# Third layer of a graph network: target products between the sum's products, register offsets read four at a time

## The chip, the cores and the metric

The kernel runs on one core of a Trainium2 chip. The metric is the device time of one execution in microseconds. The engines are TensorE (PE; its weight loads are listed as PEld), VectorE (DVE), ScalarE (ACT), GpSimd (POOL) and SyncE (SP), which only issues DMAs here.

## The reference

Four graph layers follow each other over 2048 nodes of 64 features and 65536 edges (`src`, `dst`, sorted by `dst`), each with a residual and a layer norm. Cut to the two layers that the change touches:

```python
# second layer: attention over edges, 8 heads of 8
m      = leaky_relu(xl[src] + xr[dst] + edge_attr @ W_e.T, 0.2)
logits = einsum('ehc,hc->eh', m, att[0])
ex     = exp(logits - segment_max(logits, dst)[dst])
agg    = segment_sum(ex / (segment_sum(ex, dst)[dst]) * xl[src], dst)
h      = relu(layer_norm(agg + bias + x) * gamma + beta)
# third layer: a two-layer network per edge, mean over a node's edges
e      = concatenate([x[src], x[dst]], axis=1)
m      = relu(e @ W1 + b1) @ W2 + b2
out    = segment_sum(m, dst) / maximum(count(dst), 1)
```

## The kernel before

The edges are cut into tiles of 128, and four tiles (G = 4) make a step. With tiles that straddle two blocks of nodes counted twice there are 132 steps (NQ). A tile's target nodes lie in one block of 128 nodes, whose offset in the tables is a number that the kernel computes itself (`slotB`). TensorE therefore reads the offsets into registers (`bring_places`, L522 to L527) and uses them as addresses.

Three loops run over these steps, each unrolled by four (`steps`, L271: the first four steps are written out, the rest is a hardware loop of four steps a turn, `s` being the place in the turn). Every engine has its own program, and semaphores (`done`, L265) set the order between them.

**First pass of the second layer, "l1"** (`step1` on TensorE L735, on VectorE L1302). For three of a step's four tiles GpSimd gathers the source rows from DRAM by indirect DMA (L475). For the fourth, "near", TensorE makes them: VectorE writes the marks of the sources (`onehot_S`, L1242, in two halves of 8 blocks each), and `take_near` (L549) multiplies the marks of all 16 blocks with three bf16 parts of the table, 48 products of 64 columns at L556. `take1` (L717) waits for the step's edge attributes, transposes them (L721) into the upper part of the bank `ga`, does the near products, multiplies the attributes with their weight (L724, fp32) and adds the target rows, 4 tiles x 3 parts at register addresses (L729), from the marks of the targets (`onehot_T`, L1233). ScalarE copies the transposed attributes out (L931) and the near rows (L876). VectorE adds the gathered rows (L1308), which frees the bank, and does the rest up to the logits. SyncE stores each step's rows for the second pass and loads the attributes three steps ahead (L373 to L388).

**Second pass of the second layer, "l1b"** (`step1b`, L784 and L1400). VectorE makes a step's marks (L1255) and its weighted rows (L1404), and TensorE adds them up with four fp32 products at register addresses (L780).

**Third layer, "l2"** (`step2`, L820 and L1440). TensorE's order in step q is: near products of step q+1, target products of step q+1 (`take_targets`, L539, 12 of 128 columns at L545), transpose of its near rows (L808), the four fp32 sum products of step q (`sum_rows`, L561, at L566), then the projection of the near rows (L812), which completes the bank of step q+1. VectorE then adds the gathered rows (L1444), ScalarE applies the relu (L983, L984), and only then may the sum products of that step run. VectorE also makes the marks: those of the sum (L1255), half of the near marks, the target marks (L1239) and the other half.

In all three loops `places_of` (L531) reads the offsets: at place 0 of each turn it reads 20 of them, those of five steps. In l2 this read stands between the near and the target products.

Of the kernel before, what the change touches and what calls it, by code (L numbers as in the profile page):

```python
# [11 lines left out]
ACT = mybir.ActivationFunctionType  # L12
# [25 lines left out]
NIX = 3  # L38

# [27 lines left out]
def build(nc, io, out):  # L67
    ctx = ExitStack()
    with ctx:
# [426 lines left out]
        def _(pe):  # L496
# [32 lines left out]
            known = {}  # L529
# [9 lines left out]
            def take_targets(layer, q, s, used, places):  # L539

                done(pe, f"{layer}_ohT", q)
                done(pe, used, q - SLOTS)
                for j in range(G):
                    for part in range(3):
                        last = pe.matmul(ga[s % SLOTS][:, j * HID:(j + 1) * HID],  # L545
                                         ohT[s % SLOTS][:, j * P:(j + 1) * P],
                                         tab3[:, part, bass.ds(places[j], HID)], start=part == 0, stop=part == 2)
# [12 lines left out]

            def sum_rows(layer, q, s, rhs, width, wait_rows, places):  # L561

                wait_rows()
                done(pe, f"{layer}_oh", q)
                for j in range(G):
                    last = pe.matmul(acc[:, bass.ds(places[j], width)], oh[s % SLOTS][:, j, :], rhs(s, j),  # L566
                                     start=False, stop=True, skip_group_check=True)
                last.then_inc(S(f"{layer}_sum"), 1)

# [147 lines left out]
            def take1(q, s, i, places):  # L717
                pe.wait_ge(S(f"l1_attr{s}"), i * (16 * G) + 16 * G)
                done(pe, "l1_z", q - SLOTS)
                pe.nop(nofuse=True)  # L720
                pe.transpose(ga[s % SLOTS][0:G * ED, 2 * P:3 * P], atr[s][:, :], ident[:, :]).then_inc(S("l1_tr"), 1)  # L721
                take_near("l1", q, s, lambda part, b: tab3[:, part, b * P:b * P + C])
# [4 lines left out]
                for j in range(G):  # L727
                    for part in range(3):
                        last = pe.matmul(ga[s % SLOTS][:, j * C:(j + 1) * C],  # L729
                                         ohT[s % SLOTS][:, j * P:(j + 1) * P],  # L730
                                         tab3[:, part, C:NB * P][:, bass.ds(places[j], C)],
                                         start=False, stop=j == G - 1 and part == 2, skip_group_check=True)
                last.then_inc(S("l1_ga"), 1)
# [4 lines left out]
            take1(0, 0, 0, bring_places(0, 1))  # L738
# [45 lines left out]
            def step1b(q, s, i):  # L784
                sum1b(q, s, places_of(q, s)[0])
# [28 lines left out]
            wait_next("tables_made")  # L814
            near2(0, 0)
            take_targets("l2", 0, 0, "l2_relu", bring_places(0, 1))
# [38 lines left out]
        def _(act):  # L855
# [9 lines left out]
            def bring_ids(layer, q, s):  # L865

                for name in {"l1": ("ohT", "ohS"), "l2": ("ohT", "ohS"), "l3": ("ohS",)}[layer]:
                    done(act, f"{layer}_{name}", q - GS if name == "ohT" else 2 * (q - GS) + 1)
# [59 lines left out]
            def attrs(q, s, i):  # L928
                done(act, "l1_tr", q)
                done(act, "l1_ga", q - SLOTS)  # L930
                act.activation(atT[s % SLOTS][:, :], ga[s % SLOTS][0:G * ED, 2 * P:3 * P], ACT.Copy).then_inc(S("l1_atT"), 1)  # L931
# [77 lines left out]
        def _(v):  # L1009
# [232 lines left out]
            def onehot_S(layer, q, s, i, half):  # L1242

                if half == 0:
# [3 lines left out]
                part = slice(half * NB // 2, (half + 1) * NB // 2)  # L1248
                v.tensor_tensor(ohS[s % SLOTS][:, part, :], ids[:, None, :].to_broadcast([P, NB // 2, P]),  # L1249
# [246 lines left out]
```

## Time and profile before

| | us |
|---|---|
| median of 3 runs (2024.72 to 2042.11) | 2024.97 |
| the profiled execution | 2025.34 |
| its span, first to last instruction | 2023.6 |
| TensorE busy, and its share | 1603.8, 79% |
| VectorE busy | 1256.7, 62% |
| GpSimd busy | 835.1, 41% |

The profile is of one execution. Its groups of instructions are listed by line of the kernel and by engine; times of a single instruction are in ns. An instruction's idle time is that of its engine just before it, put down to what ended it; "issue" means that nothing in the profile was waited for. PEclk is the share of the full TensorE clock of 2.4 GHz that was granted. A line with PEldq is the instruction queue of TensorE: register work, branches, waits.

### The profile page before, as it was taken

To read this page: it belongs to the slowest core of one execution; us is meant where nothing else is said; L and a number is where in the kernel's file an instruction comes from. 1 tells how busy PE (TensorE), PEld (TensorE's weight loads), DVE (VectorE), ACT (ScalarE), POOL (GpSimd) and SP (SyncE) were. 2 spreads that over 40 slices of the span, in tenths; PEclk is the share of its full clock that TensorE was granted. 3 is DMA by queue.
4 is the path that set the end of the run, shared out by engine and by line. 5 is a ranking of instruction groups with operands and counts; after the bars stand their busy time and mean duration, and the time that the engine had idled before them with its cause. 6 is when DMAs were issued, how large, how long until landed. Compare 5 with 4: busy or idle time off the path is not lost.

```text
span 2023.6 us, 61951 instructions
## 1 busy us (share of the span) xinstructions
PE 1603.8 (79%) x20545; PEld 1258.8 (62%) x20546; DVE 1256.7 (62%) x2252; ACT 397.8 (20%) x1103; POOL 835.1 (41%) x807
## 2 busy tenths in 40 slices
PE   4566679688888888887177736999999999999866
PEld 2344423267776767776177735878787878787723
DVE  7766654477777777778888865555455555555512
ACT  0355510011111111112121111222222222222200
POOL 0000000077777777773000006666566665666200
PEclk7655579879889989888599967999899998999987
DMA  1000034045444544443033317222222222223310
GB/s 34 1 0 0 0 144 193 24 98 107 105 107 106 108 106 107 108 109 74 0 109 114 109 31 305 72 72 72 72 68 71 72 71 69 72 72 71 116 26 11
DMA packets 207696, 162.11 MB, mean 80 GB/s; under 512 B 121633, under 2 KB 192682, under 8 KB 205613
## 3 DMA queue, kind: packets, MB, share of 16 engines
q1 hardware_dynamic: 143437, 78.44, 13.4%
q0 software_dynamic: 25344, 38.98, 8.6%
q10 hardware_dynamic: 38880, 44.25, 8.4%
q8 instruction: 19, 0.31, 0.1%
q14 instruction: 16, 0.13, 0.0%
HBM read 123.73 MB, written 36.87 MB: 79 GB/s over the span
## 4 chain that ended last, share of the span: by engine, by line
PE 50%; DVE 18%; DMA 13%; issue 11%; POOL 3%; SPq 3%; ACT 2%; DVEq 1%; POOLq 0%; ACTq 0%
PE ps L556 11%; PE ps L545 9%; DMA adj<-xl_table,idx 8%; PE ps L566 8%; DMA xl_rows<-adj 3%; PE ps L677 3%; PE ps L661 3%; PE ps L812 3%; POOL adj L475 3%; PE ps L843 3%; DVE low L1197 3%; SPq L304 2%; PE ps L780 2%; PE ps L687 2%; DVE adj L1249 1%
## 5 line engine op out<-in xcount | busy, mean ns | idle before, releaser
L475 POOL DMA_INDIRECT adj<-a_table,idx x396 | 419.7, 1060 | 534.5 <-DMA a_table<-adj 275.3
L475 POOL DMA_INDIRECT adj<-xl_table,idx x396 | 410.9, 1038 | 520.2 <-DMA idx<-srcI 399.7
L556 PE MATMUL ps<-low,adj 128*128 128x64 bf16 x12768 | 468.8, 201 | 9.9 <-DVE adj L1249 9.9
L556 PEld LDWEIGHTS ps<-low,adj 128*128 128x128 bf16 x12768 | 439.5, 103 | 33.0 <-issue 7.7
L1249 DVE TENSOR_TENSOR adj<-low,adj 128x1024 bf16<-128x1024 f16 x536 | 366.7, 685 | 17.8 <-DMA low<-step_ids 17.7
L1444 DVE TENSOR_TENSOR low<-ps,adj 128x384 f32<-128x384 f32 x132 | 73.6, 558 | 317.2 <-PE ps L812 317.2
L545 PE MATMUL ps<-low 128*128 x1596 | 195.8, 237 | 37.6 <-DVE low L1239 36.9
L545 PEld LDWEIGHTS ps<-low 128*128 128x128 bf16 x1596 | 145.8, 102 | 74.5 <-issue 41.5
L661 PE MATMUL ps<-low 128*128 128x128 bf16 x768 | 108.9, 295 | 81.4 <-issue 59.6
L566 PE MATMUL ps<-low 128*128 128x128 f32 x1056 | 165.8, 305 | 0.0
L1255 DVE TENSOR_TENSOR low<-col_f,dstL 128x512 f32<-128x512 f32 x198 | 135.5, 684 | 29.9 <-PE ps L780 24.4
L566 PEld LDWEIGHTS ps<-low 128*128 128x128 f32 x1056 | 142.7, 210 | 16.2 <-issue 0.7
L661 PEld LDWEIGHTS ps<-low 128*128 128x128 bf16 x768 | 87.3, 114 | 102.9 <-issue 99.1
L1197 DVE TENSOR_TENSOR low<-low 128x2048 bf16<-128x2048 f16 x96 | 112.9, 1225 | 55.6 <-PE ps L661 55.4
L729 PEld LDWEIGHTS ps<-low 128*128 128x128 bf16 x1596 | 97.1, 100 | 73.7 <-issue 56.4
L729 PE MATMUL ps<-low 128*128 x1596 | 129.5, 201 | 5.3 <-DVE low L1239 4.9
L1308 DVE TENSOR_TENSOR low<-ps,adj 128x256 f32<-128x256 f32 x132 | 55.9, 424 | 110.9 <-DMA adj<-xl_table,idx 54.4
L983 ACT ACTIVATE low<-low 128x384 f32<-128x384 f32 x132 | 69.1, 524 | 272.3 <-DVE low L1444 272.3
L898 ACT ACTIVATE adj<-ps (+1 forms) x97 | 99.6, 1026 | 98.0 <-PE ps L661 64.1
L724 PE MATMUL ps<-web,low 64*128 64x256 f32 x266 | 102.8, 469 | 0.0
L721 PE MATMUL ps<-ident,adj 128*64 128x128 f32 x133 | 38.9, 293 | 73.6 <-DVE low L1308 38.1
L1239 DVE TENSOR_SCALAR low<-low,part_f 128x512 bf16<-128x512 bf16 x267 | 94.1, 352 | 0.1
(303 smaller groups left out, 1666.8 us busy)
## 6 DMA issues: line engine op xcount, KB each, us to landing
low<-step_ids ACTq DMA_DIRECT2D x270, 160.0 KB
xl_rows<-adj SPq DMA_DIRECT2D x132, 128.0 KB
adj<-xl_rows SPq DMA_DIRECT2D x132, 128.0 KB, 2.0
adjacency<-adj SPq DMA_DIRECT2D x8, 2048.0 KB, 7.8
adj<-adjacency SPq DMA_DIRECT2D x8, 2048.0 KB, 10.3
adj<-in_edge_attr_dram SPq DMA_DIRECT2D x540, 8.0 KB
adj<-xl_table,idx POOLq DMA_INDIRECT x396
adj<-a_table,idx POOLq DMA_INDIRECT x396
```

The costliest lines, as they stand in the source:

```text
L475: pool.indirect_dma_start(dst(r, j), None, table[:, :], bass.IndirectOffsetOnAxis(idx[u][:, r * G + j:r * G + j + 1], 0)) \
L545: last = pe.matmul(ga[s % SLOTS][:, j * HID:(j + 1) * HID], ohT[s % SLOTS][:, j * P:(j + 1) * P], tab3[:, part, bass.ds(places[j], HID)], ...
L556: last = pe.matmul(kv[s % SLOTS][:, 0:C], ohS[s % SLOTS][:, b, :], table(part, b), start=b == 0 and part == 0, stop=b == NB - 1 and part = ...
L566: last = pe.matmul(acc[:, bass.ds(places[j], width)], oh[s % SLOTS][:, j, :], rhs(s, j), start=False, stop=True, skip_group_check=True)
L661: last = pe.matmul(flat[:, bass.ds(slots[u * STA + r], P)], ohA[u][:, 2 * e, :, j], ohA[u][:, 2 * e + 1, :, j], start=False, stop=True, sk ...
L724: pe.matmul(ga[s % SLOTS][:, 0:G * C], atT[s % SLOTS][:, :], web[:, :, :].rearrange("p j c -> p (j c)"), start=True, stop=False, skip_grou ...
L729: last = pe.matmul(ga[s % SLOTS][:, j * C:(j + 1) * C], ohT[s % SLOTS][:, j * P:(j + 1) * P], tab3[:, part, C:NB * P][:, bass.ds(places[j] ...
L898: act.activation(rows_of[:, :, 0:PW * W8].rearrange("p i (w n) -> p w i n", n=W8), flat[:, bass.ds(src, PW * P)].rearrange("p (w i n) -> p ...
L1197: v.tensor_tensor(ohA[u], ids[:, :, None, :].to_broadcast([P, 4, P, GA]), kcolA[:, None, :, :].to_broadcast([P, 4, P, GA]), ALU.is_equal) \
L1239: v.tensor_scalar(o, ids, part_f[:, 0:1], None, ALU.is_equal) \
L1249: v.tensor_tensor(ohS[s % SLOTS][:, part, :], ids[:, None, :].to_broadcast([P, NB // 2, P]), node16[:, part, :], ALU.is_equal).then_inc(S( ...
L1255: v.tensor_tensor(bufs[s % len(bufs)][:, :, :], col_f[:, None, 0:P].to_broadcast([P, G, P]), dstL[:, bass.ds(q * G, G)][:, :, None].to_bro ...
```

## The change

- **l2 on TensorE.** The target products of step q+1 come tile by tile, three products each, and behind each tile's three stands one of the four sum products of step q. The transpose of the near rows stands behind the second sum product. The waits for the relu and for the sum's marks move in front of the first sum product.
- **Offsets.** `places_of` goes. l1 reads four offsets at the start of each `take1`, l1b four in each step, l2 four at the start of each step (eight at place 0, for this step and the next).
- **l1 on TensorE.** The attributes' product comes first, and the twelve target products stand between the near products, one behind each block but every fourth. The attributes are transposed one step earlier, at the end of a step, into banks 0 and 1 of PSUM instead of the upper part of `ga`.
- **Marks.** The near marks are made in four parts of 4 blocks (CUTS) instead of two of 8, and TensorE waits for each part. In l1 the target marks are made two steps ahead instead of one, and stand between the first two parts.

```diff
+CUTS = 4
-            def places_of(q, s):
-                if s == 0:
-                    turn = bring_places(q, GS + 1)
-                    for k in range(GS + 1):
-                        known[k] = turn[k * G:(k + 1) * G]
-                return known[s], known[s + 1]
...
+            def target(q, s, j, part, width, places, table, start, stop):
+                return pe.matmul(ga[s % SLOTS][:, j * width:(j + 1) * width], ohT[s % SLOTS][:, j * P:(j + 1) * P],
+                                 table[:, part, :][:, bass.ds(places[j], width)], start=start, stop=stop,
+                                 skip_group_check=True)
...
-            def take_near(layer, q, s, table):
+            def take_near(layer, q, s, table, between=None):
                 done(pe, f"{layer}_near", q - SLOTS)
                 for b in range(NB):
-                    if b % (NB // 2) == 0:
-                        done(pe, f"{layer}_ohS", 2 * q + b // (NB // 2))
+                    if b % (NB // CUTS) == 0:
+                        done(pe, f"{layer}_ohS", CUTS * q + b // (NB // CUTS))
                     for part in range(3):
                         last = pe.matmul(kv[s % SLOTS][:, 0:C], ohS[s % SLOTS][:, b, :],
...
+                    if between:
+                        between(b)
...
+            def turn_attrs(q, s, i):
                 pe.wait_ge(S(f"l1_attr{s}"), i * (16 * G) + 16 * G)
+                pe.nop(nofuse=True)
+                pe.transpose(ps[0:G * ED, s % SLOTS, 0:P], atr[s][:, :], ident[:, :]).then_inc(S("l1_tr"), 1)
+            def take1(q, s):
+                places = bring_places(q, 1)
                 done(pe, "l1_z", q - SLOTS)
...
+                def targets(b):
+                    if b % 4 < 3:
+                        last = target(q, s, b // 4, b % 4, C, places, tab3[:, :, C:NB * P], False, b == NB - 2)
...
             def step1(q, s, i):
-                take1(q + 1, (s + 1) % GS, i + (s + 1) // GS, places_of(q, s)[1])
+                take1(q + 1, (s + 1) % GS)
+                turn_attrs(q + 2, (s + 2) % GS, i + (s + 2) // GS)
...
             def step1b(q, s, i):
-                sum1b(q, s, places_of(q, s)[0])
+                sum1b(q, s, bring_places(q, 1))
...
             def step2(q, s, i):
+                if s == 0:
+                    both = bring_places(q, 2)
+                    known[0], known[1] = both[0:G], both[G:2 * G]
+                else:
+                    known[s + 1] = bring_places(q + 1, 1)
                 near2(q + 1, (s + 1) % GS)
-                here, there = places_of(q, s)
-                take_targets("l2", q + 1, (s + 1) % GS, "l2_relu", there)
-                turn_near2(q + 1, (s + 1) % GS)
-                sum_rows("l2", q, s, lambda s, j: pay[s % SLOTS][:, j, :], HID, lambda: done(pe, "l2_relu", q), here)
+                for j in range(G):
+                    targets2(q + 1, (s + 1) % GS, j, known[s + 1])
+                    if j == 0:
+                        done(pe, "l2_relu", q)
+                        done(pe, "l2_oh", q)
+                    last = pe.matmul(acc[:, bass.ds(known[s][j], HID)], oh[s % SLOTS][:, j, :], pay[s % SLOTS][:, j, :],
+                                     start=False, stop=True, skip_group_check=True)
+                    if j == 1:
+                        turn_near2(q + 1, (s + 1) % GS)
+                last.then_inc(S("l2_sum"), 1)
                 project_near2(q + 1, (s + 1) % GS)
...
-            def onehot_S(layer, q, s, i, half):
+            def onehot_S(layer, q, s, i, k):
...
+                def marks(k):
+                    onehot_S("l1", q + 2, (s + 2) % GS, i + (s + 2) // GS, k)
+                marks(0)
+                onehot_T("l1", q + 2, (s + 2) % GS, i + (s + 2) // GS, ("l1_ga",), idb[(s + 2) % GS][:, P:P + EC])
+                marks(1)
```

`targets2` is three calls of `target` for one tile, with the waits for the target marks and for the bank ahead of tile 0.

## Rows read from the trace of the kernel before

**Rows 1.** Busy time by stretch: us, then each engine's busy time (count), clock, DMA
```profile
core 0: us, PE busy (x) PEld busy (x) DVE busy (x) ACT busy (x) POOL busy (x), PEclk, DMA share, GB/s
430.00:930.00 500.00, 433.68 (x7841) 352.68 (x7842) 371.78 (x874) 61.72 (x249) 386.26 (x374) 0.90 0.49 107
1013.00:1165.00 152.00, 121.06 (x1040) 113.00 (x1041) 126.62 (x264) 29.95 (x133) 0.00 (x0) 1.00 0.38 111
1253.00:1907.00 654.00, 615.47 (x9072) 528.77 (x9072) 336.63 (x642) 151.31 (x511) 391.40 (x373) 0.92 0.29 75
```
**Rows 2.** L475 in l1: ns min/median/max, first and last start; then idle us, times
```profile
L475 POOL DMA_INDIRECT adj<-xl_table,idx x374: 940/947/1466, 429.9 to 929.3; - x187
  issue: 95.8, 314
  DVE low L1308: 10.1, 33
  DMA xl_rows<-adj: 8.2, 27
```
**Rows 3.** L524, the offset reads, in l1b, in l1 and in l2
```profile
L524 PEldq TENSOR_LOAD <-slotB x33: 1357/1359/1370, 1013.1 to 1162.0; - x33
...
L524 PEldq TENSOR_LOAD <-slotB x34: 342/1360/1549, 409.7 to 926.7; - x34
...
L524 PEldq FUSED_REGOPS  x32: 51/51/51, 1256.1 to 1891.0; - x32
```
**Rows 4.** Who waited for whom, 1013 to 1165: us in total, times, longest
```profile
PEld ps L780 <- issue: 38.7, 33, 1.4
...
DVE low L1255 <- PE ps L780: 24.4, 30, 1.0
```
**Rows 5.** The chain of waits in l2: start us, us, what
```profile
1271.26 1.50 PE ps L556 x48
1272.77 1.26 PE ps L545 x12
1274.03 0.17 PE ps L808
1274.20 1.15 PE ps L566 x8
1275.36 0.43 PE ps L812 x2
...
1276.59 0.48 issue
```
**Rows 6.** Instructions in order of time in l2: start, us, what [idle before]
```profile
1271.19 1.57 PE L556 MATMUL ps<-low,adj 128*128 128x64 bf16 x48
1272.32 0.26 ACT L984 ACTIVATE low<-ps 128x128 f32<-128x128 f32 x1
1277.08 0.69 DVE L1249 TENSOR_TENSOR adj<-low,adj 128x1024 bf16<-128x1024 f16 x1
1277.31 1.26 POOL L475 DMA_INDIRECT adj<-a_table,idx  x1 [0.94 <-DVE low L1444]
1277.68 0.35 DVE L1239 TENSOR_SCALAR low<-low,part_f 128x512 bf16<-128x512 bf16 x1
1278.44 1.61 PE L545 MATMUL ps<-low 128*128 x12 [1.16 <-DVE low L1239]
1280.13 0.94 POOL L475 DMA_INDIRECT adj<-a_table,idx  x1 [0.30 <-issue]
```
**Rows 7.** Busy time by stretch: one turn at full clock, one fall of it
```profile
1276.59:1295.96 19.37, 18.21 (x291) 15.41 (x288) 10.49 (x21) 4.74 (x17) 12.62 (x12) 1.00 0.30 74
...
1299.50:1306.30 6.80, 6.80 (x72) 6.29 (x72) 2.62 (x5) 1.19 (x4) 3.15 (x3) 0.50 0.21 54
```
**Rows 8.** The chain of waits, one turn later
```profile
1299.61 2.02 PE ps L566 x8
1301.64 0.72 PE ps L812 x2
1302.36 2.68 PE ps L556 x48
```
**Rows 9.** TensorE in order of time in l1
```profile
427.12 0.69 PE L556 MATMUL ps<-low,adj 128*128 128x64 bf16 x18
427.74 0.70 PE L724 MATMUL ps<-web,low 64*128 64x256 f32 x2
...
450.30 0.52 PE L729 MATMUL ps<-low 128*128 x12
450.65 0.28 PE L721 MATMUL ps<-ident,adj 128*64 128x128 f32 x1
450.77 1.56 PE L556 MATMUL ps<-low,adj 128*128 128x64 bf16 x48
...
829.28 1.36 PE L729 MATMUL ps<-low 128*128 x10
```

More of the change, by code:

```diff
@@ L558, in take_near @@
                                          stop=b == NB - 1 and part == 2, skip_group_check=True)
+                    if between:
+                        between(b)
                 last.then_inc(S(f"{layer}_near_ps"), 1)
[L561 to L568, printed above, removed]
             wait_next("begunA_made")
@@ L726, in take1 @@
                 done(pe, "l1_ohT", q)
[L727 to L733, printed above, removed]
+                def targets(b):
+                    if b % 4 < 3:
+                        last = target(q, s, b // 4, b % 4, C, places, tab3[:, :, C:NB * P], False, b == NB - 2)
+                        if b == NB - 2:
+                            last.then_inc(S("l1_ga"), 1)
+                take_near("l1", q, s, lambda part, b: tab3[:, part, b * P:b * P + C], targets)
             def step1(q, s, i):
-                take1(q + 1, (s + 1) % GS, i + (s + 1) // GS, places_of(q, s)[1])
+                take1(q + 1, (s + 1) % GS)
+                turn_attrs(q + 2, (s + 2) % GS, i + (s + 2) // GS)
             wait_next("tables_made")
-            take1(0, 0, 0, bring_places(0, 1))
+            for q in range(2):
+                turn_attrs(q, q, 0)
+            take1(0, 0)
             steps(pe, step1)
@@ L814, in _, with targets2 @@
             wait_next("tables_made")
+            known = {}
+            def targets2(q, s, j, places):
+                if j == 0:
+                    done(pe, "l2_ohT", q)
+                    done(pe, "l2_relu", q - SLOTS)
+                for part in range(3):
+                    target(q, s, j, part, HID, places, tab3, part == 0, part == 2)
             near2(0, 0)
-            take_targets("l2", 0, 0, "l2_relu", bring_places(0, 1))
+            places = bring_places(0, 1)
+            for j in range(G):
+                targets2(0, 0, j, places)
             turn_near2(0, 0)
@@ L867, in bring_ids @@
                 for name in {"l1": ("ohT", "ohS"), "l2": ("ohT", "ohS"), "l3": ("ohS",)}[layer]:
-                    done(act, f"{layer}_{name}", q - GS if name == "ohT" else 2 * (q - GS) + 1)
+                    done(act, f"{layer}_{name}", q - GS if name == "ohT" else CUTS * (q - GS) + CUTS - 1)
                 act.dma_start(idb[s % GS][:, :], ids_dram[bass.ds(q, 1), 0:P + EC].to_broadcast([P, P + EC])) \
@@ L1247, in onehot_S @@
                 ids = idb[s][:, 0:P].bitcast(F16)
[L1248 to L1249 removed]
+                part = slice(k * NB // CUTS, (k + 1) * NB // CUTS)
+                v.tensor_tensor(ohS[s % SLOTS][:, part, :], ids[:, None, :].to_broadcast([P, NB // CUTS, P]),
                                 node16[:, part, :], ALU.is_equal).then_inc(S(f"{layer}_ohS"), 1)
@@ L1318, in step1 @@
                     .then_inc(S("l1_wgt"), 1)
-            onehot_T("l1", 0, 0, 0, ("l1_ga",), idb[0][:, P:P + EC])
+                marks(3)
             for q in range(2):
-                for half in range(2):
-                    onehot_S("l1", q, q, 0, half)
+                onehot_T("l1", q, q, 0, ("l1_ga",), idb[q][:, P:P + EC])
+                for k in range(CUTS):
+                    onehot_S("l1", q, q, 0, k)
             steps(v, step1)
@@ L1446, in step2 @@
                 onehot("l2", q, oh, s)
-                onehot_S("l2", q + 2, (s + 2) % GS, i + (s + 2) // GS, 0)
-                onehot_T("l2", q + 2, (s + 2) % GS, i + (s + 2) // GS, ("l2_ga",), idb[(s + 2) % GS][:, P:P + EC])
-                onehot_S("l2", q + 2, (s + 2) % GS, i + (s + 2) // GS, 1)
+                for k in range(CUTS):
+                    onehot_S("l2", q + 2, (s + 2) % GS, i + (s + 2) // GS, k)
+                    if k == 0:
+                        onehot_T("l2", q + 2, (s + 2) % GS, i + (s + 2) // GS, ("l2_ga",),
+                                 idb[(s + 2) % GS][:, P:P + EC])
             for q in range(2):
-                for half in range(2):
-                    onehot_S("l2", q, q, 0, half)
+                for k in range(CUTS):
+                    onehot_S("l2", q, q, 0, k)
                 onehot_T("l2", q, q, 0, ("l2_ga",), idb[q][:, P:P + EC])
```

23 lines of the change are left out of this document (5 added, 18 removed).

## The prediction

> **What bounds the kernel now.** I read the table by stretches first, because the change touches three edge loops of 132 steps each and nothing else. They are the second layer's first pass (430 to 930 us), its second pass (1013 to 1165) and the third layer (1253 to 1907). In the first TensorE and GpSimd are both near 80% busy. In the third TensorE is busy 615 of 654 us and GpSimd 391 [rows 1].
>
> *First pass, "l1".* GpSimd issues 374 gathers between 429.9 and 929.3 us, so one every 499.4/373 = 1.339 us. Its idle time is 0.3 us ahead of each (95.8 us over 314 in the largest part) and nothing longer [rows 2]. It never waits in earnest: three gathers a step make 4.02 us, and this loop goes at GpSimd's pace. A gather at its shortest costs 0.94 + 0.30 us, or 3.73 a step, so some 0.29 us a step are delays within the gathers.
>
> *Second pass, "l1b".* The offset reads (L524) start 33 times from 1013.1 to 1162.0, one per four steps: 148.9/32 = 4.65 us [rows 3]. One read of 20 offsets takes 1.36 us. TensorE's weight queue stands idle 38.7 us over 33 times with nothing to wait for but its own issue, VectorE waits 24.4 us on TensorE's sum, and the clock is at its upper level throughout [rows 1, 4]. The reader should see that TensorE's instruction stream sets the pace, not its array.
>
> *Third layer, "l2".* The chain of waits is TensorE from end to end: 48 near products 1.50 us, 12 target products 1.26, a transpose 0.17, the four sum products (8 records) 1.15, the projection 0.43, together 4.51 a step [rows 5]. In every fourth step the chain leaves TensorE. The queue is reading 20 offsets, and the targets start after 1.16 us of idle array [rows 6]. From one such place to the next (1276.59 to 1295.96) it is 19.37 us, all at the full clock [rows 5, 7]. Over the whole loop the period is longer: 31 intervals from 1256.1 to 1891.0 us give 20.48 [rows 3]. The rest is the clock. From 1299.5 to 1306.3 us it was granted at 0.50, the level of 1.2 GHz, and there the same sums took 2.02 and the near products 2.68 us [rows 7, 8]. These 6.8 us follow a read with its idle array and slow targets. At (20.48 - 19.37) x 33 they cost about 36 us in all.
>
> Why do 12 targets cost 1.26 us? In the run after the idle place they last 1.61 us from first start to last end. Less one record's 0.23, this makes 1.38/11 = 0.125 us apart [rows 6]. Their addresses are register values, so each is prepared in the queue. Static products of 64 columns follow at (1.57 - 0.19)/47 = 0.029 us, so the array would need about 0.058 for 128 columns (estimate). The targets are issue-bound, the sum products (0.29 each) array-bound. That is the slack which mixing them can use.
>
> **The change, part by part.**
>
> *Mixing in l2.* Array work of the mixed part is 12 x 0.058 + 0.17 + 1.15 = 2.0 us. Issue work is 12 x 0.125 = 1.50, four sum products at about 0.12 and three waits and a transpose at 0.1 each (estimates; the whole issue of such a step, loop included, is at most (4.65 - 1.36)/4 = 0.82 in l1b), together 2.4. Before it was 1.26 + 0.17 + 1.15 = 2.58 one after the other. The first sum product now stands behind three targets instead of twelve, but it needs the relu, which ends 1.39 us after the near products' first start (1272.58 against 1271.19, when they themselves need 1.40) [rows 6]. With the signal it comes about when the three targets are through; I allow 0.05 us. The saving is 2.58 - 2.4 plus the small lead that the queue has behind the near products: 0.2 a step, 0.8 per four. The ends are 0 (all issue) and 0.58 (all array) a step.
>
> *Offset reads.* A read of four took 0.34 us, one of 20 took 1.36, so 0.064 per further offset and 0.60 for eight [rows 3]. Per four steps l2 reads 8+4+4+4, 1.62 instead of 1.36 us. But the reads now stand behind the projection: 0.43 us of projection and a last sum product of 0.29 are still on the array. That 0.7 hides a read of 0.34 with its address work (0.17 between neighbours, an estimate). It hides most of 0.60, but the loop's branch falls there too; I leave 0.5 bare per four steps. The ends are 0 and the 1.16 of before. Saving 0.66. The cycle becomes 19.37 - 0.8 - 0.66 = 17.9, over 33 cycles -48 us.
>
> *The clock in l2.* Its fall follows the idle array and the slow targets, and both shrink. Ends: nothing (0) and all of the 36 us; I take half, -18.
>
> *l1b* gets no cover. Its stream is full: 4.65 - 1.36 = 3.29 us of other issue, then 4 x 0.34, then three more places with address work and gap, 3 x 0.17 = 0.51. That is 5.16 against 4.65, over 33 cycles **+17 us**. Ends: +2 (no gaps) and +30 (0.3 each). VectorE's wait of 24.4 us gets shorter and buys nothing, since the offsets come no sooner.
>
> *l1 on TensorE.* The attributes' transpose is issued one step earlier, behind the targets. On SyncE's queue the four attribute loads wait for that transpose and so only come free sooner. On TensorE the wait for the attributes now precedes the next step's near products. In ScalarE's order the copy out of the transpose keeps its place. The new step has an offset read 0.34 + 0.17, the attribute product 0.7, near and target products together (issue 12 x 0.125 + 48 at no more than 0.029, mostly hidden in each other: 2.0 to 2.9), transpose and waits 0.4: 3.6 at my choice of 2.0. It stays under GpSimd's 4.02, where it costs nothing, and even a faster one gains nothing. The onehot for targets comes two steps ahead, covered by VectorE's free quarter (372 of 500 us busy) [rows 1].
>
> *Marks in quarters (l1, l2).* VectorE's marks of 1024 elements take 0.69 us, with the next starting 0.60 later [rows 6]. Four of half the size take about 0.33 each, +0.1 a step, on an engine with room in both loops. What they can touch is the gathers. With a mark starting beside it a gather took 1.26 us, else 0.94 [rows 6]. The delays in l1 are 0.29 a step. Shorter pieces may let GpSimd in sooner (by half: -19 us) or, being longer in total, less often (+10); I take -5. The Trainium skill, page "SBUF — State Buffer", section "Who interferes with whom", says that VectorE and GpSimd share a port pair as an exclusive lock held for the whole instruction. By that rule shorter marks shorten each block and the sum would be at the lower of my two ends; the two levels above agree with a lock.
>
> **Sum.** -48 - 18 + 17 - 5 = -54 us. The profiled execution is 2025.3 us (span 2023.6), and the median of the runs is 2024.97, so no correction: **1971 us**.
>
> **Rivals.**
>
> *A. Each change of operand type bares a weight load.* The mixed order goes from bf16 to fp32 and back eight times a step more or less, twice before. Between the near products and the fp32 attribute product the step is 0.12 us instead of 0.029 [rows 9], so 0.09 bare. Eight less two at 0.09 would be 0.5 a step and take up the 0.2 saved. Some of it falls into time when the array waits for issue anyway: left is about 0.6 per four steps from both gains, -20, no relief of the clock. With +17 and -5 that is **2016 us**. Against it: in l1 the last of twelve targets (bf16) starts at 450.30 + 0.52 - 0.20 = 450.62, the transpose (fp32) at 450.65 and the near products at 450.77, one transpose later; the bared load belongs to operands of 64 rows [rows 9]. The Trainium skill, page "TensorE: Matmul & The Clock Gate", Part 3, "What overlaps and what doesn't", says that a weight load overlaps running matmuls only where the row group differs. By that rule mixing could hide no load and A or worse would hold; the near products, full rows, with 0.098 loads at 0.029 spacing, speak against it.
>
> *B. Offset reads stay bare in l2.* Then 4 x 0.51 replace the 1.16: 19.37 - 0.8 + 0.9 = 19.5 per four steps, and with more idle array the clock is no better. l2 gains nothing, l1b loses 17, the marks give 5: the change doesn't do what it says, **2037 us**. Against it: the queue is ahead of the array by several products whenever the array is at fp32.
>
> *C. Slower: at mixed products issue and array times add up.* If a static product can't be queued past a register one, each target costs its full 0.125 in line with its neighbours. In l1 near and targets then need 1.41 + 1.50 = 2.9, the step 4.4 instead of 4.02, +50 us; this decides as soon as the step passes 4.02. In l2 the order gains nothing, the reads 0.66 x 33 = 22. Sum +50 - 22 + 17: **2070 us**. For it: the runs of targets at 0.13 in l1. Against it: another run of 12 lasts only 0.52 us, 0.03 apart, because the queue was ahead [rows 9].
>
> *D. More than forecast:* array-bound in l2 at full clock. GpSimd then bounds at about 4.1 us a step, as in l1: 33 x 16.4 = 541 instead of 676, -135 + 17 - 19: **1890 us**.
>
> **How the numbers follow.** Forecast 0.60 (own range 1935 to 2002), A 0.15, B 0.08, C 0.10, D 0.07. The range 1935 to 2040 leaves out C and D and a little of the forecast's ends. About 1% is what this measurement can tell from no change. Faster by over 1% (under 2004.7): 0.57 of the forecast, 0.04 of A, 0.07 of D, together 0.68. Slower (over 2045.2): C, 0.10. Same: 0.22.
>
> **What would show it.** Offset reads 396 or so in number, 0.34 us each. l1b: five hundred and more ns longer per four steps, the stretch near 170 us. l2: 17.9 us per four steps at full clock and fewer stretches at 0.50. l1: gathers still 0.3 us apart. I am wrong if TensorE's target and sum products together last over 2.5 us a step (A), if near products wait for issue each step (B), or if GpSimd waits in l1 for VectorE (C).

## The result, and the profile after

| | before | after |
|---|---|---|
| median, us (4 runs each, side by side) | 2027.01 (2024.72 to 2042.11) | 1924.12 (1923.48 to 1924.58) |
| the profiled execution, and its span, us | 2025.34, 2023.6 | 1923.48, 1921.7 |
| l1: start of the logits' first scan, which follows it | 958.2 | 941.4 |
| l1b: one turn of four steps | 4.65 | 5.13 |
| l2: one turn of four steps | 20.50 | 17.24 |

The ratio is 0.9477, with an interval of 0.9438 to 0.9517: 5% faster, 102 us in the profiled executions. That is nearly twice the forecast 54 us, and outside the range. Executions more than 1.5% above the fastest of their kernel are left out of medians and ratios, which concerns three of the ten of a7 alone. In the table an l2 turn is worked out from GpSimd's twelve gathers a turn, between 1280 and 1780 us of each trace: 500.0 us from the first start to the last, over 348 intervals, times 12, gives 17.24 (before: 498.9/292 x 12 = 20.50). All later figures of l2 turns are made in this way, those of l1 turns likewise between 430 and 918 us.

Busy time by stretch after, the columns and loops of [rows 1]:

```profile
core 0: us, PE busy (x) PEld busy (x) DVE busy (x) ACT busy (x) POOL busy (x), PEclk, DMA share, GB/s
429.00:920.00 491.00, 376.36 (x8003) 300.71 (x8000) 388.13 (x1145) 57.54 (x254) 375.45 (x379) 0.93 0.51 111
996.00:1160.00 164.00, 139.97 (x1022) 111.49 (x1023) 132.98 (x261) 29.91 (x133) 0.00 (x0) 0.99 0.36 102
1256.00:1806.00 550.00, 533.53 (x9018) 471.31 (x9017) 351.81 (x894) 149.93 (x508) 359.82 (x371) 1.00 0.37 86
```

In the third layer the clock is now granted in full from end to end, where it was 0.92. With falls to 0.50 [rows 7] that mean makes 0.08/0.5 = 16% of the 654 us, some 105 us, at the lower level before.

The offset reads after, in l1b, and the gathers in l1 (duration in ns, first and last start), which answer to [rows 3] and [rows 2]:

```profile
L525 PEldq TENSOR_LOAD <-slotB x132: 330/335/346, 996.3 to 1164.2; - x132
```
```profile
L476 POOL DMA_INDIRECT adj<-xl_table,idx x387: 940/957/2624, 420.0 to 920.0; - x194
its engine sat idle before it (us, times) until:
  issue: 112.2, 368
```

l1b: 167.9 us over 131 intervals, times 4, is 5.13 a turn. l1: GpSimd still stands idle 0.3 us ahead of each gather and no longer (112.2/368), so it still sets the pace there. What got shorter is the gather itself: its mean went from 1038 to 997 ns.

The chain of waits in l2 after, as in [rows 5]:

```profile
1502.11 1.51 PE ps L543 x48
1503.62 0.17 PE ps L532 x3
1503.79 0.42 PE ps L830 x2
1504.21 0.17 PE ps L532 x3
1504.38 0.34 PE ps L830 x2
1504.72 0.11 PE ps L794
1504.83 0.17 PE ps L532 x3
1504.99 0.35 PE ps L830 x2
1505.34 0.17 PE ps L532 x3
1505.51 0.36 PE ps L830 x2
1505.87 0.42 PE ps L798 x2
```

L543 are the near products, L532 the targets, L830 the sum's products, L794 the transpose and L798 the projection. The step takes 4.18 us (1502.11 to 1506.29), the mixed part of it 2.25 (1503.62 to 1505.87) where 2.58 stood one after the other. The timeline of TensorE at place 0 and its waits in the whole loop (us in total, times, longest) show what is left of the 1.16 us of idle array in [rows 6]:

```profile
1515.12 1.57 PE L543 MATMUL ps<-low,adj 128*128 128x64 bf16 x48 [0.47 <-issue]
```
```profile
PE ps L543 <- issue: 14.7, 31, 0.5
```

4 x 4.18 + 0.47 = 17.19, the turn.

### The profile page after: what moved, and what is told of

Same layout as the page of the kernel before. It is cut to its first block, busy times and chain, and to the rows that moved or that the text cites. A ratio compares the mean times of both kernels' runs of the same rounds, so it can differ in the third digit from the quotient of the medians.

```text
span 1921.7 us, 63690 instructions
## 1 busy us (share of the span) xinstructions
PE 1480.9 (77%) x20546; PEld 1145.5 (60%) x20547; DVE 1293.2 (67%) x2789; ACT 392.0 (20%) x1103; POOL 789.0 (41%) x807
## 4 chain that ended last, share of the span: by engine, by line
PE 51%; DMA 15%; DVE 14%; issue 9%; SPq 6%; POOL 3%; ACT 2%; ACTq 1%; DVEq 0%; POOLq 0%
PE ps L543 11%; PE ps L830 10%; DMA adj<-xl_table,idx 8%; PE ps L766 7%; PE ps L532 5%; SPq L305 5%; DMA xl_rows<-adj 4%; PE ps L656 3%; PE ps L640 3%; PE ps L852 3%; DVE low L1206 3%; PE ps L798 3%; POOL adj L476 3%; PE ps L666 2%; DMA low<-step_ids 1%
## 5 line engine op out<-in xcount | busy, mean ns | idle before, releaser
L476 POOL DMA_INDIRECT adj<-a_table,idx x396 | 389.8, 984 | 480.4 <-DMA a_table<-adj 289.4
L543 PEld LDWEIGHTS ps<-low,adj 128*128 128x128 bf16 x12768 | 460.8, 100 | 92.8 <-issue 59.2
L543 PE MATMUL ps<-low,adj 128*128 128x64 bf16 x12768 | 493.4, 197 | 25.2 <-issue 14.9
L1258 DVE TENSOR_TENSOR adj<-low,adj 128x512 bf16<-128x512 f16 x1072 | 423.7, 416 | 19.6 <-DMA low<-step_ids 19.5
L532 PE MATMUL ps<-low 128*128 x3192 | 421.1, 210 | 0.0
L532 PEld LDWEIGHTS ps<-low 128*128 128x128 bf16 x3192 | 293.3, 101 | 5.1
L830 PE MATMUL ps<-low 128*128 128x128 f32 x1056 | 256.1, 324 | 1.5 <-ACT low L993 1.4
L830 PEld LDWEIGHTS ps<-low 128*128 128x128 f32 x1056 | 158.1, 189 | 26.8 <-issue 2.3
L640 PEld LDWEIGHTS ps<-low 128*128 128x128 bf16 x768 | 87.3, 114 | 102.8 <-issue 99.0
L885 ACT ACTIVATE adj<-ps 128x64 f32<-128x64 f32 x132 | 29.5, 223 | 396.2 <-PE ps L543 271.3
L707 PEld LDWEIGHTS ps<-web,low 64*128 64x128 f32 x266 | 41.0, 193 | 92.2 <-ACT low L940 85.9
L766 PE MATMUL ps<-low 128*73 128x128 f32 x528 | 73.0, 283 | 18.3 <-ACT adj L975 15.0
```

What stands on the lines that cost most here:

```text
L476: pool.indirect_dma_start(dst(r, j), None, table[:, :], bass.IndirectOffsetOnAxis(idx[u][:, r * G + j:r * G + j + 1], 0)) \
L532: return pe.matmul(ga[s % SLOTS][:, j * width:(j + 1) * width], ohT[s % SLOTS][:, j * P:(j + 1) * P], table[:, part, :][:, bass.ds(places[ ...
L640: last = pe.matmul(flat[:, bass.ds(slots[u * STA + r], P)], ohA[u][:, 2 * e, :, j], ohA[u][:, 2 * e + 1, :, j], start=False, stop=True, sk ...
L707: pe.matmul(ga[s % SLOTS][:, 0:G * C], atT[s % SLOTS][:, :], web[:, :, :].rearrange("p j c -> p (j c)"), start=True, stop=False, skip_grou ...
L766: last = pe.matmul(acc[0:SUMW, bass.ds(places[j], P)], pay1b[s][:, j, 0:SUMW], oh1b[s][:, j, :], start=False, stop=True, skip_group_check= ...
L830: last = pe.matmul(acc[:, bass.ds(known[s][j], HID)], oh[s % SLOTS][:, j, :], pay[s % SLOTS][:, j, :], start=False, stop=True, skip_group_ ...
```

## The experiments

The kernels a1 to a9 start from the changed kernel, b1 to b5 from the one before. Diffs are cut to their core.

**What l2's gain is made of.** First the order alone is undone: targets, transpose and sum products stand apart again, the reads stay small.

```diff
                     targets2(q + 1, (s + 1) % GS, j, known[s + 1])
-                    if j == 0:
-                        done(pe, "l2_relu", q)
-                        done(pe, "l2_oh", q)
+                turn_near2(q + 1, (s + 1) % GS)
+                done(pe, "l2_relu", q)
+                done(pe, "l2_oh", q)
+                for j in range(G):
                     last = pe.matmul(acc[:, bass.ds(known[s][j], HID)], oh[s % SLOTS][:, j, :], pay[s % SLOTS][:, j, :],
                                      start=False, stop=True, skip_group_check=True)
-                    if j == 1:
-                        turn_near2(q + 1, (s + 1) % GS)
```

> The changed kernel, but in the third layer all twelve targets stand ahead of the transpose and the four sum products again; the offset reads stay small and at the start of a step. Theory (mixing saves 0.33 us a step, the small hidden reads alone keep the clock up): +0.33 x 132 = +44 us, full clock: 1968 us. Rival (the clock is kept up by mixing, not by the reads): falls of the clock come back as well, up to +36 us more: 2004 us. Second rival (mixing as such gives nothing, the gain was reads and clock): 1924 to 1960 us, with a step of 4.2 us at full clock.

1951.45 us, ratio 0.9605 (0.9582 to 0.9628); a turn of 18.14. Its chain, its row of busy time with the clock, and TensorE's waits at place 0:

```profile
1501.26 1.28 PE ps L532 x12
1502.54 0.17 PE ps L794
1502.71 1.10 PE ps L831 x8
1503.82 0.42 PE ps L798 x2
1504.23 1.50 PE ps L543 x48
```
```profile
1280.00:1780.00 500.00, 494.23 (x7822) 419.45 (x7822) 303.99 (x772) 130.56 (x441) 321.37 (x331) 1.00 0.32 80
```
```profile
PE ps L543 <- issue: 5.8, 27, 0.2
```

The mixed order is worth 18.14 - 17.24 = 0.90 us a turn, 27 us by the medians, where 44 were expected. A step took 4.47 us here (1.28 + 0.17 + 1.10 + 0.42 + 1.50) against 4.18, so mixing saves 0.29 a step or 1.16 a turn; but the read at place 0 is bare for 0.21 us here (5.8/27) and for 0.47 in the mixed order, which takes 0.26 back. The time lies in the range of the second rival, the step doesn't (it said 4.2). The clock stayed at 1.00 in l2.

Then the reads alone: mixed order, but 20 offsets read at place 0 between near and target products, as before.

```diff
-                if s == 0:
-                    both = bring_places(q, 2)
-                    known[0], known[1] = both[0:G], both[G:2 * G]
-                else:
-                    known[s + 1] = bring_places(q + 1, 1)
                 near2(q + 1, (s + 1) % GS)
+                if s == 0:
+                    turn = bring_places(q, GS + 1)
+                    for k in range(GS + 1):
+                        known[k] = turn[k * G:(k + 1) * G]
```

> The changed kernel, but in the third layer the offsets are read 20 at a time between near and target products of place 0, as before; the products stay mixed. Theory: the idle array at place 0 is 1.16 us instead of 0.47, +0.7 per turn, +23 us at full clock: 1947 us. If the falls of the clock hang on this idle time, they come back, up to +36 us more: 1983 us. Rival (the place of the reads does not matter): 1924 us.

1960.91 us, 0.9655 (0.9626 to 0.9685); a turn of 18.25, 1.01 more than after, where 0.7 was expected. TensorE's waits in the loop, its row with the clock, and a place 0 in order of time:

```profile
PE ps L532 <- DVE low L1247: 33.9, 29, 1.2
```
```profile
1280.00:1780.00 500.00, 467.07 (x7750) 410.06 (x7749) 301.49 (x765) 129.10 (x437) 319.10 (x330) 1.00 0.32 79
```
```profile
1501.34 1.57 PE L543 MATMUL ps<-low,adj 128*128 128x64 bf16 x48
1504.07 0.47 PE L532 MATMUL ps<-low 128*128 x3 [1.16 <-DVE low L1247]
...
1507.03 1.57 PE L543 MATMUL ps<-low,adj 128*128 128x64 bf16 x48
```

The idle array is back (33.9/29 = 1.17 each, put down to VectorE though the queue is reading). The step at place 0 takes 5.69 us (1501.34 to 1507.03), 1.51 more than the others; the idle array is 1.16 of it. The clock still stays at 1.00. So neither the slow targets alone nor the idle alone brings it down. Both together, TensorE's l2 wholly as before beside the new l1 and l1b (a7): the edits of a3 and a4 in one kernel.

> The changed kernel with TensorE's third layer wholly as before: products apart, 20 offsets read between near and target products. Each of the two alone cost 27 us (apart) and 37 us (read) and left the clock up. Theory (the clock falls only where idle array and slow targets come together): the two add up, 64 us, and the falls come back with about 36 us more, near 100 us of half clock in the third layer: 2024 us, of which l2's period 20.5 us. Rival (the falls need something else of before, such as marks in halves): 1924 + 64 = 1988 us with the clock at 1.00.

2024.5 us by seven executions, 0.9954 (0.992 to 0.9988); 2024 were expected. The turn is 20.45 and the clock has fallen again:

```profile
1280.00:1780.00 500.00, 471.40 (x6947) 404.72 (x6946) 269.92 (x685) 115.82 (x392) 284.74 (x294) 0.92 0.29 71
```

By medians the whole l2 change is worth 2024.5 - 1924.1 = 100.4 us; the parts give 27.3 and 36.8, and 36.3 come only with both undone. That is about the 36 us which the forecast had put on the clock. By the ratios, each against the kernel before beside it, the four are 97, 26, 36 and 35 us. The turns say the same with a little left over: 20.45 - 17.24 - 0.90 - 1.01 = 1.30 us a turn come only with both, 20.45 - 19.37 = 1.08 of them above a turn at full clock [rows 7]. (The profiled execution of a7 took 2034 us.) The reverse (b1) puts the new `step2` of TensorE, order and reads, into the kernel before; l1, l1b and the marks in halves stay as they were there.

> The kernel before with the third layer's order and reads on TensorE alone (marks in halves, second layer as before). Theory (the third layer is the whole gain but l1's gathers): the loop goes from 20.5 to 17.5 us per turn, -3.0 x 33 = -99 us: 1928 us against 2027 of before. Rival (it needs the marks in quarters or other parts): over 1945 us.

1938.51 us, 0.954 (0.9497 to 0.9583), a turn of 17.32 with the clock at 1.00. l2 carries nearly the whole gain. The time missed its expectation by 10 us: from l2's first gather to the end b1 takes 717.4 us against 811.7 before, 94 less, while that first gather comes 7.6 us later than before (1219.5 against 1211.9), with nothing changed ahead of it. So much a stage differs here from one trace to the next.

**Where the mixed step still loses.** In a5 the addresses of l2's targets are fixed numbers, so the rows are those of wrong blocks and the sums are not the reference's, but no product is left out; a6 is a5 with the order of a3.

```diff
-                                 table[:, part, :][:, bass.ds(places[j], width)], start=start, stop=stop,
+                                 table[:, part, :][:, j * P:j * P + width] if width == HID else table[:, part, :][:, bass.ds(places[j], width)], start=start, stop=stop,
```

> The changed kernel with the third layer's target products at fixed addresses, so that no register work stands ahead of them (the rows are then those of the wrong blocks: the sums are not the reference's; no product is left out). It shows the array's own time for the mixed order. Theory (mixing at like row counts bares no weight loads once the queue is ahead): mixed part 12 x 0.056 + 0.11 + 8 x 0.112 + 0.1 = 1.8 to 2.0 us instead of 2.25, a step of 3.9 us, where GpSimd's gathers bound: l2 about 15.7 us per turn, 1865 us. Rival A (each change from bf16 to fp32 bares about 0.1 us of weight load): the first two fp32 records of a tile stay 0.208 us apart although the queue is ahead, mixed part 2.15 us or more: 1900 us.

> As the run with fixed target addresses, but with targets, transpose and sum products one after the other (the sums are again those of the wrong blocks). Theory (register addresses are what makes the targets slow): twelve targets take 12 x 0.056 = 0.67 us instead of 1.26 and the step is 1.51 + 0.67 + 0.17 + 1.05 + 0.43 = 3.8 to 3.9 us: as fast as the mixed order at fixed addresses, or faster if rival A holds. If the targets still take over 1.2 us, the address is not the reason.

a5: 1881.42 us, 0.9255 (0.9195 to 0.9316), turn 15.74. a6: 1870.62 us, 0.9202 (0.9149 to 0.9256), turn 15.30. Each ran twice only, and the two intervals overlap. The chains of a5, then of a6:

```profile
1501.55 0.17 PE ps L532 x3
1501.72 0.29 PE ps L830 x2
```
```profile
1500.63 1.51 PE ps L543 x48
1502.14 0.67 PE ps L532 x12
1502.81 0.11 PE ps L794
1502.92 1.00 PE ps L831 x8
```

With fixed addresses twelve targets take 0.67 us instead of 1.28, 0.056 each, near the estimate of the forecast (0.058). So their slowness was issue. The turn of a5 is the expected 15.7; its time is 16 us over the expectation, some 11 of them in l1, whose turn was 15.89 in its trace instead of 15.55, with nothing changed there. Without the issue time mixing no longer gains: tile by tile a tile's targets and sum product cost 0.17 + 0.285 = 0.455, apart 0.67/4 + 0.25 = 0.42, and the turn is 0.44 longer mixed. In a6 GpSimd has become the bound of l2, idle 0.3 us ahead of each gather and no longer:

```profile
L476 POOL DMA_INDIRECT adj<-a_table,idx x363: 940/944/1347, 1279.6 to 1741.3; - x182
its engine sat idle before it (us, times) until:
  issue: 110.3, 362
```

**l1b.** One read of 16 offsets at place 0:

```diff
-                sum1b(q, s, bring_places(q, 1))
+                if s == 0:
+                    turn1b[0] = bring_places(q, GS)
+                sum1b(q, s, turn1b[0][s * G:(s + 1) * G])
```

> The changed kernel, but the second pass of the second layer reads its offsets 16 at a time, once per turn of four steps. Theory (the pass goes at the pace of TensorE's instruction queue): a turn takes 3.29 us of other issue plus one read of 16, 0.08 + 16 x 0.064 = 1.10, with 0.06 of gap, 4.45 us instead of 5.13, over 33 turns -22 us: 1902 us. Rival (the pass is bound by VectorE or by the array, the smaller reads cost nothing): 1924 us, no change.

1901.8 us, 0.9368 (0.9343 to 0.9393), as expected. The read rows:

```profile
L525 PEldq TENSOR_LOAD <-slotB x33: 1104/1107/1112, 996.6 to 1137.7; - x33
```

141.1/32 = 4.41 a turn instead of 5.13: l1b goes at the pace of TensorE's issue. Of the 0.72 the reads themselves are 4 x 0.335 - 1.107 = 0.23; the rest is left for the address work and gaps at three more places. No kernel here with the right sums was faster by more than the noise.

**l1 and the marks.** Five kernels share out the 17 us that l1 won: (a2) the changed kernel with marks in halves, CUTS = 2; (b4) the kernel before with marks in quarters; (b2) before, with all of l1's new order on TensorE, its small reads and the target marks two steps ahead, halves kept; (b3) before, with l1's offsets read four at a time; (b5) before, with the attributes turned a step ahead and the target marks two ahead.

The edits, each under its name; b2's `take1` and its marks are as in the change, and a2 and b4 also place VectorE's halves or quarters:

```diff
# a2, from after
-CUTS = 4
+CUTS = 2
# b4, from before
+CUTS = 4
...
-                    if b % (NB // 2) == 0:
-                        done(pe, f"{layer}_ohS", 2 * q + b // (NB // 2))
+                    if b % (NB // CUTS) == 0:
+                        done(pe, f"{layer}_ohS", CUTS * q + b // (NB // CUTS))
# b2, from before
+                    if between:
+                        between(b)
...
+                take_near("l1", q, s, lambda part, b: tab3[:, part, b * P:b * P + C], targets)
# b3, from before
-                take1(q + 1, (s + 1) % GS, i + (s + 1) // GS, places_of(q, s)[1])
+                take1(q + 1, (s + 1) % GS, i + (s + 1) // GS, bring_places(q + 1, 1))
# b5, from before
+                turn_attrs(q + 2, (s + 2) % GS, i + (s + 2) // GS)
...
-                onehot_T("l1", q + 1, (s + 1) % GS, i + (s + 1) // GS, ("l1_ga",), idb[(s + 1) % GS][:, P:P + EC])
+                onehot_T("l1", q + 2, (s + 2) % GS, i + (s + 2) // GS, ("l1_ga",), idb[(s + 2) % GS][:, P:P + EC])
```

> The changed kernel with the near marks made in two halves of 8 blocks again (TensorE waits for halves, VectorE makes half, target marks, half). Theory (long marks hold up GpSimd's gathers): in l1 a gather's mean goes back from 0.99 to 1.03 us and the pass gets 17 us longer, the third layer stays as it is, its gathers have room: 1941 us. Rival (the gathers got shorter for another reason, the place of the marks or TensorE's order): 1924 us.

> The kernel before with nothing but the marks in four parts. Theory (after the run with halves on the changed kernel, which cost at most 3 us): within 5 us of before, and the gathers' mean in l1 stays near 1.03 us. Rival (short marks alone shorten the gathers' delays): l1 10 to 19 us shorter. Second rival (four waits and the longer sum of marks cost): some us slower.

> The kernel before with the new first pass of the second layer alone: targets between near products, attributes turned a step ahead, target marks two steps ahead, offsets four at a time; marks stay in halves, the rest as before. Theory (z no longer waits for late targets, VectorE's marks fall at a steady place between the gathers, whose mean goes from 1.04 to 1.00 us): 132 x 3 x 0.04 = -12 us to -17 us against before. Rival (l1 is bound by GpSimd and nothing of this reaches it): no change within 5 us.

> The kernel before, but the first pass of the second layer reads its offsets four at a time, each ahead of its own step. Theory (once per turn the read of 20 makes TensorE's targets late, VectorE's sum then misses its place between the gathers, 20 waits of 43 us in all): those waits go and the pass gets 10 to 15 us shorter. Rival (the targets' own time matters): under 4 us.

> The kernel before, but in the same pass the attributes are transposed one step ahead, into their own banks, and the target marks are made two steps ahead; offsets 20 at a time and targets behind the near products as before. Theory (the read of 20 is what makes targets late): under 4 us. Rival (the wait for the attributes' copy in TensorE's order is what made them late): 10 to 15 us shorter.

| | median us | ratio | l1 turn | mean gather l1, l2 (ns) |
|---|---|---|---|---|
| before | | | 16.06 | 1038, 1060 |
| after | 1924.12 | 0.9477 | 15.55 | 997, 984 |
| a2 | 1926.30 | 0.9484 (0.9462 to 0.9505) | 15.60 | 1001, 1121 |
| b4 | 2027.63 | 0.9998 (0.9977 to 1.0019) | 16.00 | 1035, 984 |
| b2 | 2014.77 | 0.9938 (0.9912 to 0.9965) | 15.60 | 1002, 1062 |
| b3 | 2020.92 | 0.9970 (0.9948 to 0.9992) | 15.98 | 1029, 1062 |
| b5 | 2021.30 | 0.9982 (0.9960 to 1.0005) | 15.86 | 1024, 1060 |

The theory behind a2, that quarters are what shortens l1's gathers, fell. What b2 changes does it, 12 us by the medians: the new order on TensorE with the small reads and the target marks two steps ahead. It does it with halves as well as with quarters, and quarters without it change nothing (b4). The gathers in the profile's list of groups (busy us, mean ns; idle before, releaser), of b2 (l1) and of b4 (l2):

```profile
L475 POOL DMA_INDIRECT adj<-xl_table,idx x396 | 396.8, 1002 | 519.2 <-DMA idx<-srcI 398.8
```
```profile
L476 POOL DMA_INDIRECT adj<-a_table,idx x396 | 389.5, 984 | 568.9 <-DMA a_table<-adj 278.4
```

Which part of the order, the runs leave open. Before, VectorE's add waited for TensorE's targets 21 times in l1 for 45.1 us; with small reads (b3) that is almost gone:

```profile
DVE low L1308 <- DMA adj<-xl_table,idx: 88.5, 105, 1.7
...
DVE low L1308 <- PE ps L729: 9.7, 8, 1.4
```

Yet the gathers of b3 were only 9 ns shorter, and those of b5 14 of 41; b1, with the same l1 as before, had them 10 ns longer (1048). Kernels with the l1 of after (a1 and a3 to a9 too) had turns of 15.49 to 15.89, those with the l1 of before or with its marks in quarters (b1, b4) 16.00 to 16.14. So b3 at 15.98 is hardly outside the latter, and b5 at 15.86 can't be told from the whole new order by its trace. By the medians against before, run beside them, b3 is worth 5 us, b5 some 4 (its interval includes no change), and b2 12. The 10 to 15 us that were expected of b3 did not come, nor does either alone make up b2. That VectorE's marks fall beside the gathers' sensitive part less often when VectorE isn't held up and then catches up is argued, not shown.

**Two tries to go further,** both on top of a1. a8 reads four offsets ahead of the near products at place 0 and four behind them. a9 also puts nine targets between the near products and the last three behind the second sum product.

```diff
                 if s == 0:
-                    both = bring_places(q, 2)
-                    known[0], known[1] = both[0:G], both[G:2 * G]
+                    known[1] = bring_places(q + 1, 1)
...
+                near2(q + 1, (s + 1) % GS, between)
+                if s == 0:
+                    known[0] = bring_places(q, 1)
```

In a8 the call of `near2` has no `between`; in a9 that issues one target behind each near block of 0 to 2, 4 to 6 and 8 to 10.

> The changed kernel, l1b reading 16 offsets once per turn, and in the third layer the eight offsets of place 0 split: four at the start, four behind the near products, where the queue is some 17 products (0.5 us) ahead of the array. Theory: the 0.47 us of idle array at place 0 fall to 0.15, -0.3 x 33 = -10 us on the 1902 us of the run with the 16-offset read: 1892 us. Rival (a read behind the near products delays the targets instead, which are issue-bound): 1902 us.

> As the run before it, but nine of the twelve targets stand between the near products of the third layer (static, array-bound) and only the last three between the sum products. Theory (register products cost issue time, so they belong among products that cost array time, and among bf16 ones no weight load is bared): near and targets 1.40 + 0.50 = 1.9 us, sums, three targets and transpose 0.17 + 0.17 + 1.1 = 1.45, projection 0.43, a step of 3.8 to 3.9 us, where GpSimd's gathers (3 x 1.29 = 3.87) bound: 15.8 us per turn instead of 17.3, 1845 us. Rival (issue of a register product holds up the near products behind it, 9 x 0.125 in line): step 4.4 us, 1910 us or more.

a8: 1913.53 us, 0.9464 (0.9419 to 0.9509). TensorE's idle at place 0 is halved,

```profile
PE ps L543 <- issue: 6.7, 30, 0.2
```

but the turn is 17.48, longer than a1's 17.23, and the time 12 us over the rival's 1902. The chain at a place 0:

```profile
1511.80 0.24 issue
1512.05 1.57 PE ps L543 x48
1513.62 0.13 issue
1513.75 0.47 PE ps L532 x3
```

Behind the near products the array now stands idle for another 0.13 us, and the first three targets take 0.47 instead of 0.17. The read there delays the targets by more than was won in front, which is the rival's mechanism. a9: 1901.7 us, 0.9388 (0.9358 to 0.9419), turn 17.36, no better than a1, where 1845 was expected and 1910 or more by the rival. Its chain:

```profile
1500.17 0.26 PE ps L543 x3
1500.43 0.05 issue
1500.49 0.23 PE ps L532
...
1502.47 0.53 PE ps L841 x4
1503.00 0.17 PE ps L532 x3
```

Near products and nine targets need 2.30 us (1500.17 to 1502.47), the rest 1.67 and gaps of issue 0.20: a step of 4.17. Up to the end of the first target it needs 0.54 us (1500.17 to 1500.71) where three near products and a target need 0.15 later on; that and the gaps cost what the hidden issue saves. So the l2 step stayed at 4.17 to 4.18 us in two different orders, and fell only when the register addresses went (a5, a6).

## Why the prediction missed

**Right: the direction, and the mechanisms of l2 and l1b.** Mixing was put at 0.2 a step and measured 0.29 (a3). That the turn came so near, 0.90 for 0.8, is in part luck, as the read at place 0 takes 0.26 of it back. l1b was put at 5.16 a turn and +17 us: it measured 5.13, and from the start of the scan to l2's first gather it went from 253.7 to 268.9 us, 15 more (0.48 x 33 = 16). The bare read at place 0 was taken as 0.5 and is 0.47. The near products' wait per step, rival B, isn't there, nor does a step in l1 pass GpSimd's pace, rival C. Rival A is there in kind and small in size: by the chains of a5 and a6 a tile's targets and sum product cost 0.035 us more mixed than apart, 0.14 a step. It shows only where issue is cheap; that in the changed kernel the same places lie within waits for issue is argued. Of rival D one half came true, the full clock; the other, a turn of 16.4 at GpSimd's pace, did not: GpSimd still waited for VectorE's sum there and the turn was 17.24.

The Trainium skill's page "TensorE: Matmul & The Clock Gate", Part 3, "What overlaps and what doesn't", was set against the change in the forecast, since by that line taken alone only loads of another row group are hidden. The twelve targets of a6, all of full rows, follow 0.056 us apart with weight loads of their own of 0.098, so the measurement speaks against that rule here.

**Wrong: "The clock in l2 ... I take half, -18."** This is the first mis-sized term. The clock did not fall less, it did not fall at all: 0.92 before, 1.00 after. a3, a4 and a7 show that it takes the idle array and the twelve slow targets in a row together, and that either cure alone brings back all, about 36 us. The size of the whole was right, the half was a guess between two ends, and no run showed a value between them: the falls of 6.8 us [rows 7] were there in about every second turn (105/6.8 = 15 of them, an estimate) or not at all.

**Wrong: "Saving 0.66" for the offset reads,** the second. The 1.16 of idle in [rows 6] was set against 0.5 still bare. Measured against the other read (a4) the small ones save 1.01 a turn, 33 us by the turns and 37 by the medians, instead of 22. The idle row counts only the array standing still. After it the first three targets take 0.47 us in a4 instead of 0.17, and the sum product behind them comes later too; the idle of 1.16 is the visible part of the 1.51 that the step at place 0 is longer. Together: forecast 17.9 for a turn at full clock, measured 17.24, of which 0.1 is the mixing, 0.35 the reads, and the remaining 0.2 came only with both (19.37 - 17.24 - 0.90 - 1.01 = 0.22).

**Wrong: "even a faster one gains nothing" and "I take -5" for l1.** It gained 17 us at the same 0.3 us of idle ahead of each gather. The premise, GpSimd's pace, was right. What failed is that the length of its gathers was taken as open only to VectorE's mark size: b2 shortened them from 1038 to 1002 ns without touching it. How the order does it stays open; that it shifts VectorE's instructions against the gathers is argued. The Trainium skill's page "SBUF — State Buffer", section "Who interferes with whom", which the forecast drew on, has the holder keep the shared ports for a whole instruction where VectorE runs in one of its 2-port modes. The marks are `tensor_tensor`, of which it says that it has no such mode and contends with GpSimd's reads, so the forecast carried the rule further than it goes. Shorter marks did shorten the gathers of l2 in b4 (1060 to 984 ns), where GpSimd had time to spare and nothing was won; in l1 (1038 to 1035) they did not.

The sum in turns: (20.50 - 17.24) x 33 = -108 for l2 (the stretch from l2's first gather to the end shows -100), -17 for l1 and +15 for l1b, together -102 in the traces. Of the 48 us missing in the forecast about 18 are the clock, 11 to 15 the reads, 12 l1, and the few that are left the mixing and l1b.

## What to carry to other kernels

Matmuls at register addresses were bound by issue here, so put one long fp32 product behind every few of them; with fixed addresses don't, as the mixed order then cost more than it hid (0.455 against 0.42 us a tile). Read registers in small pieces where the array has queued work to cover them and in one piece where the queue itself is the bound, as l1b lost 15 us by the same edit that gained 37 in l2, and won 22 by one read of 16. Where a clock loss needs two things at once, as here, curing either gets it back whole; test each alone before you put a price on it.

## What the runs showed of the hardware

- The granted clock in l2 stayed at 1.00 with 1.17 us of idle array a turn (a4), and with twelve issue-bound targets a step (a3), and averaged 0.92 with both (a7).
- A read of n offsets on TensorE's queue took 0.335 us for 4, 1.107 for 16 and 1.36 for 20: 0.064 for each and 0.08 on top.
- Twelve target products behind each other took 0.67 us with fixed addresses (a6), 0.056 each, and 1.28 with addresses in registers (a3), 0.107 each; from an empty queue the latter were 0.125 apart [rows 6].
- The same gathers took 993 (a8) to 1048 ns (b1) on average in l1, with the same 0.3 us of idle ahead of each; in l2 they took 983 (a6) to 1122 (b1), and the size of VectorE's marks alone moved them from 1060 to 984 (before, b4).
